# A sparse-attention graph kernel rebuilt around a search on TensorE, with ScalarE's pass over each adjacency tile in two halves

### What is the reference?

```python
# x, neigh: (4096, 256); adj: (4096, 4096) int32, an entry is 1 with probability 0.000976562 (about 4 in a row)
h = relu(layernorm(x))
neib_att = tanh(neigh @ Wn1 + bn1) @ Wn2 + bn2        # (4096, 32)
value    = neigh @ Wv + bv                            # (4096, 128)
x_att    = tanh(h @ Wx1 + bx1) @ Wx2 + bx2            # (4096, 32)
ws  = leaky_relu(x_att @ neib_att.T, 0.01)            # (4096, 4096)
ws  = softmax(where(adj > 0, ws, -9e15), axis=1)
out = x + concatenate([h @ Wfx + bfx, ws @ value], axis=1)
```

### What was edited?

The kernel is written anew apart from the dense path. ScalarE turns each adjacency tile to bf16, in two instructions of 2048 columns, and sums it with the same instructions. TensorE folds the 4096 columns of the tile into 512 by nine accumulating matmuls, with a power of two for each block of 512, so that one number per cell tells the column and the blocks in which it has a one. VectorE takes the eight largest of each of four segments of 128 cells and decodes them to sorted indices, up to 16 per row. The first five entries of each row are gathered to that row: one indirect DMA per tile and entry rank. What rows have beyond five goes, for a whole tile, into one extra chunk of 128 entries, gathered by a sixth indirect DMA. Scores of own entries are products and sums on VectorE, per group of four tiles; extra entries are carried to and from their chunk by small matmuls with a 0/1 matrix. Own and extra rows are weighted on VectorE and summed into PSUM by TensorE. The x side is no longer a stage: its group f = i + 2 is worked within the iteration of group i. Whole rows of x stay in SBUF, and results are added in place there. The index of a tile's gathers is written for a group at once.

The diff, cut to its core:

```diff
--- before.py
+++ after.py
-    NQ = 4
-    QW = M // NQ
-    QP = QW + 8
-    S = NQ * 8
-    SS = S + 1
-    C = 5
-    E = C * P
+    CELL = 512
+    NK = M // CELL
+    SEG = 4
+    NC = SEG * 8
+    NCAND = 3 * NC
+    RANKS = 16
+    J = 5
+    X = RANKS - J
...
+        NR = 3
+        NA = 4
+        adjt = [sb(f"adjt{b}", [P, M], i32) for b in range(NA)]
+        bits = [sb(f"bits{b}", [P, M], bf16) for b in range(2)]
+        cand = sb("cand", [P, R, NCAND])
+        index = [sb(f"index{b}", [P, R, RANKS], u32) for b in range(2)]
+        colsall = sb("colsall", [P, 2, R, J + 1, TW])
+        cols = [colsall[:, b] for b in range(2)]
...
-            def gather(g, r):
-                t = R * g + r
-                pool.wait_ge(index_ready, through(t))
-                pool.wait_ge(summed_up, through(t - R))
-                pool.sem_inc(pool_gate, 1)
-                for c in range(C):
-                    nc.gpsimd.indirect_dma_start(cols[r][:, c, :], None, table[:, :],
-                                                 bass.IndirectOffsetOnAxis(ap=index[r][:, c:c + 1], axis=0),
+            def gather(g):
+                b = g % 2
+                pool.wait_ge(index_ready, g + 1)
+                if g >= 2:
+                    pool.wait_ge(mixed, g - 1)
+                for r in range(R):
+                    for j in range(J):
+                        nc.gpsimd.indirect_dma_start(cols[b][:, r, j, :], None, table[:, :],
+                                                     bass.IndirectOffsetOnAxis(ap=index[b][:, r, j:j + 1], axis=0),
+                                                     bounds_check=M, oob_is_err=False).then_inc(gathered[b], 16)
+                pool.wait_ge(xindex_ready, g + 1)
+                for r in range(R):
+                    nc.gpsimd.indirect_dma_start(cols[b][:, r, J, :], None, table[:, :],
+                                                 bass.IndirectOffsetOnAxis(ap=xindex[:, r:r + 1], axis=0),
+                                                 bounds_check=M, oob_is_err=False).then_inc(xgathered[b], 16)
...
+            def search(t):
+                b = t % 2
+                pe.wait_ge(adj_read, 2 * t + 1)
+                if t >= 2:
+                    pe.wait_ge(cells_kept, SEG * (t - 1))
+                nc.tensor.matmul(psS[b][:], ones16[:], colcode[:], start=True, stop=False)
+                for k in range(NK):
+                    if k == NK // 2:
+                        pe.wait_ge(adj_read, 2 * t + 2)
+                    last = nc.tensor.matmul(psS[b][:], bitdiag[:, k, :], bits[b][:, k * CELL:(k + 1) * CELL],
+                                            start=False, stop=k == NK - 1)
+                last.then_inc(searched, 1)
...
+            def mix(g):
+                b = g % 2
+                pe.wait_ge(weighted, g + 1)
+                pe.wait_ge(backx_ready, g + 1)
+                for j in range(J):
+                    nc.tensor.matmul(psMix, ident[:], cols[b][:, :, j, 0:DO], start=j == 0, stop=False)
+                pe.wait_ge(xweighted, g + 1)
+                for r in range(R):
+                    last = nc.tensor.matmul(psMix[:, r, :], pickT[b][:, r, :], cols[b][:, r, J, 0:DO],
+                                            start=False, stop=r == R - 1)
+                last.then_inc(mixed, 1)
...
+            for i in range(-1, G):
+                f = i + 2
+                if exists(f):
+                    search(R * f)
+                    turn_x(f)
+                if exists(i + 1):
+                    place_extra(i + 1)
+                if exists(i):
+                    spread_scores(i)
+                if exists(f):
+                    search(R * f + 1)
+                    wide_x(f)
+                if exists(i):
+                    give_back(i)
+                if exists(i + 1):
+                    pick_extra(i + 1)
+                if exists(f):
+                    search(R * f + 2)
+                    turn_tx(f)
+                if exists(i):
+                    mix(i)
+                if exists(f):
+                    make_q(f)
+                    search(R * f + 3)
...
+            def read_adj(t):
+                act.wait_ge(adj_loaded[t % NA], 16 * (t // NA + 1))
+                if t >= 2:
+                    act.wait_ge(searched, t - 1)
+                for half in range(2):
+                    part = slice(half * M // 2, (half + 1) * M // 2)
+                    nc.scalar.activation(bits[t % 2][:, part], adjt[t % NA][:, part], ACT.Relu,
+                                         accum_out=adjsum[:, t, half:half + 1]).then_inc(adj_read, 1)
...
+            for i in range(-1, G):
+                f = i + 2
+                if exists(f):
+                    normalise(f)
+                    read_adj(R * f + 1)
+                    copy_T0(G + f)
+                if exists(i):
+                    exponentials(i)
+                if exists(f):
+                    read_adj(R * f + 2)
+                    tanh_hid(f)
+                    read_adj(R * f + 3)
+                    copy_txT(f)
+                if exists(f + 1):
+                    read_adj(R * (f + 1))
...
+            def cells(t):
+                g, r = t // R, t % R
+                dve.wait_ge(searched, t + 1)
+                if g > 0 and r == 0:
+                    dve.wait_ge(replaced, R * g)
+                for s in range(SEG):
+                    w = CELL // SEG
+                    nc.vector.max(cand[:, r, 8 * s:8 * s + 8], psS[t % 2][:, s * w:(s + 1) * w]).then_inc(cells_kept, 1)
...
+            def rank(g):
+                dve.wait_ge(cells_kept, SEG * R * (g + 1))
+                if g > 0:
+                    dve.wait_ge(unmask_ready, g)
+                for k in range(2):
+                    have = cand[:, :, k * NC:(k + 1) * NC]
+                    if k:
+                        dve.wait_ge(rest_ready, 2 * g + k)
+                    nc.vector.tensor_scalar(topbits[:], have.bitcast(i32), EXPBITS, None, ALU.bitwise_and).then_inc(bits_split, 1)
+                    dve.wait_ge(bits_split, 2 * g + k + 1)
+                    nc.vector.tensor_tensor(cand[:, :, (k + 1) * NC:(k + 2) * NC], have, topbits[:].bitcast(f32),
+                                            ALU.subtract).then_inc(rest_ready, 1)
+                dve.wait_ge(rest_ready, 2 * g + 2)
+                for r in range(R):
+                    nc.vector.max(code[:, r, 0:8], cand[:, r, :]).then_inc(ranked, 1)
+                for r in range(R):
+                    dve.wait_ge(ranked, 2 * R * g + r + 1)
+                    nc.vector.match_replace(cand2[:, r, :], code[:, r, 0:8], cand[:, r, :], -1.0).then_inc(replaced, 1)
+                for r in range(R):
+                    dve.wait_ge(replaced, R * g + r + 1)
+                    nc.vector.max(code[:, r, 8:16], cand2[:, r, :]).then_inc(ranked, 1)
...
+            def own_scores(g):
+                b = g % 2
+                dve.wait_ge(gathered[b], 16 * R * J * (g // 2 + 1))
+                nc.vector.tensor_tensor(prod, cols[b][:, :, 0:J, DO:TW],
+                                        pk[:, tiles(g), PKQ:PKW].unsqueeze(2).to_broadcast([P, R, J, H]),
+                                        ALU.mult).then_inc(prod_ready, 1)
+                dve.wait_ge(xgathered[b], 16 * R * (g // 2 + 1))
+                nc.vector.tensor_tensor(prodx[:], cols[b][:, :, J, DO:TW], got[:, :, PKQ:PKW], ALU.mult).then_inc(prodx_ready, 1)
+                dve.wait_ge(prod_ready, g + 1)
+                nc.vector.tensor_reduce(rawscore[:], prod, AX.X, ALU.add).then_inc(raw_ready, 1)
+                dve.wait_ge(prodx_ready, g + 1)
+                nc.vector.tensor_reduce(xscore[:], prodx[:], AX.X, ALU.add).then_inc(xscore_ready, 1)
+                dve.wait_ge(xscore_ready, g + 1)
+                nc.vector.tensor_tensor(spread[:], slot[:], xscore[:].unsqueeze(2).to_broadcast([P, R, X]),
+                                        ALU.mult).then_inc(spread_ready, 1)
+                dve.wait_ge(raw_ready, g + 1)
+                nc.vector.tensor_tensor(score[:, :, 0:J], rawscore[:], pk[:, tiles(g), PKW:PKW + 1].to_broadcast([P, R, J]),
+                                        ALU.add).then_inc(score_ready, 1)
...
+            def weigh_own(g):
+                b = g % 2
+                dve.wait_ge(pnorm_ready, g + 1)
+                own = cols[b][:, :, 0:J, 0:DO]
+                nc.vector.tensor_tensor(own, own, pnorm[:, :, 0:J].unsqueeze(3).to_broadcast([P, R, J, DO]),
+                                        ALU.mult).then_inc(weighted, 1)
...
+            for i in range(-1, G):
+                f = i + 2
+                if exists(f):
+                    cells(R * f)
+                    copy_T1(G + f)
+                if exists(i):
+                    own_scores(i)
+                if exists(i + 1):
+                    extra_places(i + 1)
+                if exists(i):
+                    softmax_in(i)
+                if exists(f):
```

(124 more changed lines are left out.)

1309 lines of the change are left out of this document (552 added, 757 removed).

### Where does the old version spend its time?

The page is one execution under the profiler, slowest core; times in us unless marked ns, Lnnn a source line. Parts: engine busy times, 40 slices in busy tenths (PEclk is TensorE's granted clock), DMA queues, the critical chain, the costliest instruction groups (busy, mean ns, idle before and its releaser), DMA issues.

```text
span 393.8 us, 7450 instructions
## 1 busy us (share of the span) xinstructions
PE 301.4 (77%) x1932; PEld 195.4 (50%) x1948; DVE 295.7 (75%) x1019; ACT 261.9 (66%) x394; POOL 204.8 (52%) x238
## 2 busy tenths in 40 slices
PE   1797978386967886987876887698698688697973
PEld 1355746234435452554644565365375454465653
DVE  1099897759999997699898788489889988654220
ACT  1287765278888884688779578379679589444441
POOL 4452131412332377467666656757747577777700
PEclk9999899585997898598799689889779699998976
DMA  5999999979999989689849838617857632322301
GB/s 152 366 413 413 414 417 413 414 265 335 310 364 384 323 284 318 203 266 349 300 142 340 321 117 278 247 37 264 297 212 220 190 79 51 78 59 47 85 3 32
DMA packets 44039, 96.53 MB, mean 245 GB/s; under 512 B 6297, under 2 KB 22408, under 8 KB 44002
## 3 DMA queue, kind: packets, MB, share of 16 engines
q1 hardware_dynamic: 27104, 71.79, 49.2%
q0 software_dynamic: 8832, 14.89, 12.6%
q10 hardware_dynamic: 8066, 9.44, 7.0%
HBM read 91.19 MB, written 6.82 MB: 249 GB/s over the span
## 4 chain that ended last, share of the span: by engine, by line
PE 20%; issue 16%; DVE 8%; DMA 7%; POOL 6%; ACT 5%; ACTq 1%; POOLq 1%; DVEq 1%
PE bankF L722 7%; DMA shared<-table,index 7%; POOL shared L524 6%; PE bankB L705 5%; DVE found L1026 3%; ACT sink L829 3%; PE bankA L693 2%; DVE hit L1134 2%; PE bankC L713 2%; ACT probT L895 1%; ACTq L910 1%; PE bankB L704 1%; PE bankB L703 1%; PE bankD L681 1%; DVE prob L1153 1%
## 5 line engine op out<-in xcount | busy, mean ns | idle before, releaser
L524 POOL DMA_INDIRECT shared<-table,index x160 | 160.2, 1001 | 76.8 <-issue 43.4
L1026 DVE FIND_INDEX8 found<-ones_i,adjt 128x8 uint32<-128x1032 int32 x128 | 156.4, 1226 | 0.0
L829 ACT ACTIVATE sink<-adjt 128x2048 bf16<-128x2048 int32 x64 | 121.4, 1897 | 2.4 <-DMA adjt<-adj 1.7
L722 PE MATMUL bankF<-shared,probT 128*128 128x128 f32 x320 | 52.6, 322 | 10.7 <-ACT probT L895 10.7
L705 PE MATMUL bankB<-colsT,xat 32*128 32x128 f32 (+1 forms) x128 | 55.9, 519 | 0.0
L1153 DVE CUSTOM_DVE_ANT_0 prob<-bankB,shared 128x640 f32<-128x640 f32 x32 | 26.3, 820 | 38.6 <-ACT shared L881 38.5
L722 PEld LDWEIGHTS bankF<-shared,probT 128*128 128x128 f32 x320 | 46.9, 228 | 16.5 <-ACT probT L895 16.2
L881 ACT ACTIVATE shared<-bankB 128x640 f32<-128x640 f32 x32 | 22.4, 699 | 37.3 <-PE bankB L705 37.3
L693 PE MATMUL bankA<-ident,shared 128*32 128x128 f32 x160 | 27.5, 312 | 14.6 <-DMA shared<-table,index 14.6
L874 ACT ACTIVATE colsT<-bankA 32x640 f32<-32x640 f32 x32 | 21.9, 685 | 18.4 <-PE bankA L693 18.3
L895 ACT ACTIVATE probT<-bankC 128x640 f32<-128x640 f32 x32 | 22.4, 700 | 14.1 <-PE bankC L713 13.6
(11 more groups left out here) (118 smaller groups left out, 537.3 us busy)
## 6 DMA issues: line engine op xcount, KB each, us to landing
adjt<-adj SPq DMA_DIRECT2D x32, 2048.0 KB, 9.7
rows<-L_gnn_neigh POOLq DMA_DIRECT2D x8, 512.0 KB, 7.3
rows<-x ACTq DMA_DIRECT2D x8, 512.0 KB, 5.6
table<-tab ACTq DMA_DIRECT2D x8, 320.0 KB, 6.8
shared<-table,index POOLq DMA_INDIRECT x160
out<-left ACTq DMA_DIRECT2D x8, 256.0 KB, 6.1
xright<-x SPq DMA_DIRECT2D x8, 256.0 KB, 9.6
out<-xright SPq DMA_DIRECT2D x8, 256.0 KB, 6.1
```

Source lines behind the costliest of these rows:

```text
L524: nc.gpsimd.indirect_dma_start(cols[r][:, c, :], None, table[:, :], bass.IndirectOffsetOnAxis(ap=index[r][:, c:c + 1], axis=0), bounds_che ...
L722: last = nc.tensor.matmul(psOut, probT[:, c * P:(c + 1) * P], cols[r][:, c, 0:DO], start=c == 0, stop=c == C - 1)
L829: nc.scalar.activation(sink[:], adjt[r][:, 2 * half:2 * half + 2, 0:QW], ACT.Relu, accum_out=adjsum[:, R * g + r, half:half + 1]).then_inc ...
L1026: nc.vector.max_index(found[:, r, 8 * q:8 * q + 8], ones_i[:], adjt[r][:, q, :]).then_inc(quarter_found, 1)
```

### How fast was the old version?

| what | before |
|---|---|
| median of 3 runs | 395.15 us (392.24 to 395.6) |
| span of the profiled execution, first to last instruction | 393.8 us |
| TensorE matmuls busy | 301.4 us (77%) |
| VectorE busy | 295.7 us (75%) |
| ScalarE busy | 261.9 us (66%) |
| GpSimd busy | 204.8 us (52%) |
| mean granted TensorE clock, as a share of full speed | 0.869 |
| DMA | 96.53 MB, mean 245 GB/s |

### Faster or slower?

Slower: a run takes 5.5% more time than it did.

The change made the kernel slower: the median of four executions is 416.02 us (413.1 to 424.67) against 394.02 us before, a ratio of 1.0547 with a 95% interval of 1.0459 to 1.0634. The forecast was 368 us. Up to 11.5 us of what is read from it is therefore missing in the others, and it is not known at which place.

The account below looks back on a forecast made before the run. GpSimd's gathers were to bound the kernel from the first gather on: 88 us start plus 192 x 1.31 us gives 340 us, then about 7 us of waits and a 21 us tail, 368 us; range 348 to 392 us.

Parts of the forecast that it names:

- at 25 to 29 us each: Per group of four tiles: estimated work of TensorE and of VectorE, against 31.4 us of gathers on GpSimd.
- From the first gather on, GpSimd sets the pace: Gather stretch: GpSimd's six gathers per tile, 192 in all, 1.31 us apart, 31.4 us per group, set the period.
- the term of about 7 us for waits on indices or buffers: Allowance in the sum for GpSimd's waits for indices or buffers, about 7 us.
- some 32 us each: Length of one group of four tiles in the gather stretch, put at 32 us.
- The start and the tail: Gathers were to start at about 88 us; the time after the last gather was put at 21 us, like before.
- The first gather needs only the neighbour table: Start of the gathers: only the table holds back the first one, so about 88 us rather than 137 us.
- the strongest way to the other side: Decoding last in VectorE's iteration, behind earlier scores: 36 us a group, 397 us; chance 0.11 of slower by over 1%.
- the price of a search matmul on TensorE, 0.42 us: Search on TensorE: nine 512-column bf16 matmuls per tile at 0.42 us, 3.8 us per tile.
- The search left VectorE: The change removes the search from VectorE, 156 us of its 296 us.
- the 49 us that were forecast: Earlier start of the gathers: about 88 us rather than 137 us.

### Why was the prediction wrong?

The forecast was 368 us, faster than before; measured were 416.02 us, slower.

**Main cause.** The forecast held that GpSimd, at 31.4 us for the 24 gathers of a group, sets the pace, and that TensorE and VectorE, at 25 to 29 us each, run beside it. They do not run beside it. The gathers of group i + 2 wait for indices. VectorE writes these after four searches, three of which stand in TensorE's queue behind matmuls of group i, and those wait for the own scores of group i, the scores of its gathered entries, on VectorE. The own scores of group i + 1 stand in VectorE's queue behind the indices, and so the loop closes. From own scores to indices it took 39.4 us in the late groups, which made a group 41.0 us; over the profiled run a group took 39.0 us on average ((365.4 - 92.2) / 7). Of the 39.4 us, 31.4 us are TensorE's queue, most of it at a granted clock of 0.50 behind a gap in which TensorE had waited for VectorE.

That the chain, and not the gathers, sets the pace is shown by what was changed on either side. With a third of the gathers left out the late groups stayed 41.0 us apart and the kernel took 411.0 us, where a pace set by the gathers would have taken 64 x 1.31 = 84 us off. With all gathers kept and only the matmuls for the bias of the x side taken from TensorE's queue (21.8 us), it took 398.4 us. With nothing left out, only the sum of the weighted rows moved behind the last search, it took 404.87 us. The kernel as changed took 413.1 to 432.31 us in eight executions; its ratio to the kernel before was 1.0547, those of the three runs 1.0414, 1.0118 and 1.0184.

**The step that failed.** It is the sentence "From the first gather on, GpSimd sets the pace", with the term of about 7 us for waits on indices or buffers that follows from it. The busy time of each engine in a group was set against that of the others, and the largest was taken as the period. As sums the figures were about right: gathers back to back started 1.31 us apart, VectorE was busy 21 to 24 us in a group and ScalarE 18.5 us where it still had adjacency tiles to read; TensorE was busy 27 us in the earlier groups and 31 to 34 us in the late cold ones. But one engine's work stood in front of the other's. Beyond 192 x 1.31 = 251 us, GpSimd's stretch of gathers held not 7 us but 55 us: 24.6 us of waits for indices, 8.7 us of waits for the mean and variance of x, which VectorE works behind the indices, some 18 us in which gathers took longer than 1.00 us, and small instructions for most of the rest. (The longer gathers cost nothing of their own where GpSimd then waited anyway.) The seven groups from the first to the eighth were to take some 32 us each and took 39.0 us, 49 us in all, of the 54 us between the forecast's 368 us and the span of 422.4 us. In the execution with a span of 410.9 us a group took about 37.4 us or more, an estimate that takes the whole 11.5 us from the seven groups.

The start and the tail were small misses: 92.2 us, not 88 us, and 25.0 us, not 21 us. The start was near in part by luck. "The first gather needs only the neighbour table" did not hold: no DMA moved anything from 84 to 88 us, so the table was written, and the gather waited for the first indices until 91.0 us.

**The other side.** The prediction named this very loop as the strongest way to the other side, at 36 us a group and 397 us in all, which is within 1% of the time before, with a chance of 0.11 for slower. The mechanism was right and its size was off: with the measured terms the sum is 92.2 us to the first gather, 7 x 39.0 us for seven groups, 32.0 us to the start of the last group's last gather and the tail of 25.0 us, 422 us in all, the span. The chance was too small because the loop was not added up: the order of its 31.4 us on TensorE and 8 us on VectorE can be read off the queues, and its length be estimated from matmul times at half clock.

**The clock.** In the kernel before, the granted clock from the first gather to the last was 0.88 on average, and the price of a search matmul on TensorE, 0.42 us, was taken from its rows; in the kernel after it was 0.47 us on average. After, it was 0.72 between these, and 0.50 for about 25 us of each late iteration, behind the gap that the new loop has in every pass. Thirty matmuls on constants put into the gap cut the way from own scores to indices from 39.4 to 28.2 us in the passes that they kept warm, which is the price of the clock. They brought the kernel only to 412.78 us: a warm pass got ahead of GpSimd, VectorE waited 4.7 and later 6.9 us for gathers to land, and the passes behind these waits were cold. With the same filler and a third of the gathers left out it took 383.42 us. So there are two limits close to each other, the loop with 28 or 39 us from own scores to indices and 1.6 to 3.4 us of VectorE on top, and the gathers at 33 to 34 us with what slows them. The wait for gathers is not the only thing that brings the clock down: in the last run it fell in a pass with no such wait, after a gap of 1.0 us like that of the two warm passes before.

**What was right.** The search left VectorE: its 156.4 us became 28.4 us of reading and some 50 us of ranking and decoding. The last addition to the table started at 73.8 us, a little sooner than the 76.3 us before, and the gathers started 45.2 us earlier, of the 49 us that were forecast. This was given back in the groups: 69.4 us more between first and last gather.

**What stays open.** Whether a clock that never fell would bring all 24 gathers per group to 34 us a group was not shown: with fifty filler matmuls per pass instead of thirty the clock fell all the same and the kernel took 413.92 us. What makes it fall or stay down in one pass and not in another like it is open. A third buffer for gathered rows was not tried; in the profile each wait ahead of a group's gathers ended with the indices or with the mean and variance, none with the buffer, so it promises nothing by itself. How far the two halves of ScalarE's pass matter was not tried either; TensorE's search waited 0.5 us in its matmuls and 1.4 us in its weight loads, in all, for ScalarE's output.

### What carries over to other kernels?

Before the largest busy share of an engine is taken as the period of a pipelined loop, follow the one chain that goes from a result of pass i to the input of pass i + 1 or i + 2 through every in-order queue, and add up all that stands in front in those queues; here it was 39 us where each engine had been put at under 32 us. If TensorE has a gap in each pass, price its part of the chain at half clock. Work that nothing waits for, like the final sum here, belongs behind the matmuls that feed the next pass: the move alone brought the median from 416.02 to 404.87 us and the ratio to the kernel before from 1.055 to 1.018. Taking an engine's load off helps little as long as the chain through another is the longer one.

### What did the runs show of the hardware that was not expected?

A large VectorE product on two SBUF inputs holds up an indirect gather. In the profile of the changed kernel each of the seven groups whose weighting (L1026, 128x2560 f32) fell among gathers has one gather of 2.7 to 3.6 us instead of 1.00 us, always one that began while the product ran, and none elsewhere. Each of the seven ended 0.86 to 0.88 us after the product's end, however early it had begun; the same holds for 48 more such gathers in the seven other profiles of the changed kernel and its variants, and the gather of 252.12 us, which had begun before the product, took its usual time. GpSimd's timeline of one, with VectorE's line from the same stretch:

```profile
252.12 1.01 POOL L439 DMA_INDIRECT colsall<-table,index  x1 [0.30 <-issue]
252.79 2.82 DVE L1026 TENSOR_TENSOR colsall<-colsall,pnorm 128x2560 f32<-128x2560 f32 x1
253.44 3.05 POOL L439 DMA_INDIRECT colsall<-table,index  x1 [0.30 <-issue]
```

That is about 2 us per group on GpSimd. No run moved the product away from the gathers, so the cause is read from this timing alone. The Trainium skill, in "SBUF — State Buffer", section "Who interferes with whom", says that such a two-input instruction shares a read port with GpSimd, but infers that the making of DMA descriptors is not touched. For an indirect gather the measurement decides: it was held beside such a product.

A bias added by a matmul of one row costs as much as a full one. The 1x160 f32 matmul took 428 ns on average and the 128x160 one 396 ns (398 and 403 ns at the median; the clock varied under both):

```profile
L538 PE MATMUL psW<-wide_wx,rowsT 128*128 128x160 f32 x128 | 33.4, 396 | 0.0
...
L536 PE MATMUL psW<-bias_x,onesrow 1*128 1x160 f32 x64 | 21.8, 428 | 0.0
```

The clock can fall while TensorE is busy. In the run with thirty filler matmuls per pass TensorE was busy 4.00 of 4.00 us in each of these windows (stretch, length, busy us, granted clock, DMA share, GB/s), and the matmuls of 332 to 337 us have 11, 45 and 160 columns; the forty-five-column ones took 1.81 us for eight there, against 1.07 us in a warm iteration:

```profile
328.00:332.00 4.00, 4.00 (x20) 1.00 0.17 39
332.00:336.00 4.00, 4.00 (x27) 0.92 0.14 31
336.00:340.00 4.00, 4.00 (x12) 0.50 0.20 44
```
